# Six more down projections of a mixture-of-experts block as three rounded passes

### Which function is being tuned?

```python
router_logits = x @ gate_w
routing_weights, selected = jax.lax.top_k(router_logits, K)
routing_weights = jax.nn.softmax(routing_weights, axis=-1)
...
gate = jax.lax.ragged_dot(hidden_sorted, gate_proj_w, group_sizes)
up = jax.lax.ragged_dot(hidden_sorted, up_proj_w, group_sizes)
down = jax.lax.ragged_dot(jax.nn.silu(gate) * up, down_proj_w, group_sizes)
...
h = _layernorm(x, axis=-1) * (1 + cb) + sb
x = x + gb * _L0_ffn_ref(h, L0_ffn_gate_w, L0_ffn_gate_proj_w, L0_ffn_up_proj_w, L0_ffn_down_proj_w)
```

### What does the change do?

The down projections of groups 9 to 14 are split too; only group 15's stays a plain fp32 multiplication, the only folded one. ScalarE's high parts and VectorE's low parts of down weights follow two tables by iteration, and the four clamp steps all run in iteration 15 of VectorE's loop.

```diff
-SPLIT_DOWN = 9
+SPLIT_DOWN = 15
...
-FOLDED = 2
+FOLDED = 1
+HIGH_DOWN = {n: (n + 1,) for n in range(4, 10)} | {11: (11,), 12: (12,), 13: (13, 14)}
+LOW_DOWN = {n: (n,) for n in range(5, 9)} | {10: (9,), 12: (10,), 13: (11, 12), 14: (13, 14)}
...
-            pool.wait_ge(up_ready, EG - 2)
+            pool.wait_ge(up_ready, EG - 1)
...
-                if EARLY <= n + 1 < SPLIT_DOWN:
-                    high_down(n + 1)
+                for i in HIGH_DOWN.get(n, ()):
+                    high_down(i)
...
-                if EARLY <= n < SPLIT_DOWN:
-                    low_down(n)
-                if EG // 2 <= n < EG // 2 + CLAMP_STEPS:
-                    clamp_gate(1, n - EG // 2)
+                for i in LOW_DOWN.get(n, ()):
+                    low_down(i)
+                if n == EG - 1:
+                    for step in range(CLAMP_STEPS):
+                        clamp_gate(1, step)
...
             def contract(n):
-                folded = n >= EG - FOLDED
-                pe.wait_ge(down_loaded[n % PLACES], loads(n))
-                if folded:
-                    pe.wait_ge(down_gated, n - (EG - FOLDED) + 1)
+                pe.wait_ge(down_gated, n - SPLIT_DOWN + 1)
                 pe.wait_ge(ht_done, n + 1)
-                dst = tail_bank if folded else down_bank
                 for k in range(FT):
-                    last = nc.tensor.matmul(dst[:, 0:DIM], ht[n % 2][:, k, :], down[n % PLACES][:, k * DIM:(k + 1) * DIM],
-                                            start=(n == EG - FOLDED and k == 0),
-                                            stop=(n in (EG - FOLDED - 1, EG - 1) and k == FT - 1))
+                    last = nc.tensor.matmul(tail_bank[:, 0:DIM], ht[n % 2][:, k, :], down[n % PLACES][:, k * DIM:(k + 1) * DIM],
+                                            start=(n == SPLIT_DOWN and k == 0), stop=(n == EG - 1 and k == FT - 1))
```

More of the change, by code:

```diff
@@ L1207, in contract_split @@
                     cols = slice(k * DIM, (k + 1) * DIM)
-                    last = nc.tensor.matmul(down_bank[:, 0:DIM], ht_lo[n % 2][:, k, :], down_hi[n % EARLY][:, cols], start=False, stop=False)
+                    last = nc.tensor.matmul(down_bank[:, 0:DIM], ht_lo[n % 2][:, k, :], down_hi[n % EARLY][:, cols], start=False,
+                                            stop=(n == SPLIT_DOWN - 1 and k == FT - 1))
                 last.then_inc(down_done, 1)
             def contract(n):
-                folded = n >= EG - FOLDED
-                pe.wait_ge(down_loaded[n % PLACES], loads(n))
-                if folded:
-                    pe.wait_ge(down_gated, n - (EG - FOLDED) + 1)
+                pe.wait_ge(down_gated, n - SPLIT_DOWN + 1)
                 pe.wait_ge(ht_done, n + 1)
-                dst = tail_bank if folded else down_bank
                 for k in range(FT):
-                    last = nc.tensor.matmul(dst[:, 0:DIM], ht[n % 2][:, k, :], down[n % PLACES][:, k * DIM:(k + 1) * DIM],
-                                            start=(n == EG - FOLDED and k == 0),
-                                            stop=(n in (EG - FOLDED - 1, EG - 1) and k == FT - 1))
+                    last = nc.tensor.matmul(tail_bank[:, 0:DIM], ht[n % 2][:, k, :], down[n % PLACES][:, k * DIM:(k + 1) * DIM],
+                                            start=(n == SPLIT_DOWN and k == 0), stop=(n == EG - 1 and k == FT - 1))
                 last.then_inc(down_done, 1)
```

### What did one profiled run look like?

How to read it: one execution, slowest core, us unless ns; L and a number is a source line. 1 busy time by engine, 2 the same in 40 slices (tenths; PEclk the granted TensorE clock), 3 DMA queues, 4 the chain that set the end, 5 groups by cost and what they waited for, 6 DMA issues and landing times.

```text
span 156.8 us, 3263 instructions; the slowest of 8 cores (155.5 to 156.8 us)
## 1 busy us (share of the span) xinstructions
PE 151.1 (96%) x957; PEld 138.9 (89%) x957; DVE 96.1 (61%) x217; ACT 94.0 (60%) x168; POOL 65.7 (42%) x51
## 2 busy tenths in 40 slices
PE   6889999999999999999999999999999999999993
PEld 6778988898998889988898898999999999999981
DVE  0235555982057720577259946699999999973331
ACT  3534655669285695856687165996888667622220
POOL 2111093399999599999999100000000000009000
PEclk9999999999999999999999999999999999999999
DMA  2999999999994000399995008999999200000000
GB/s 50 188 299 323 334 342 328 336 339 324 350 341 188 4 2 0 96 350 289 297 335 211 0 6 199 265 327 326 333 336 357 80 0 0 0 4 0 0 0 33
DMA packets 8048, 29.76 MB, mean 190 GB/s; under 512 B 992, under 2 KB 1504, under 8 KB 7520
## 3 DMA queue, kind: packets, MB, share of 16 engines
q1 hardware_dynamic: 7744, 29.30, 57.9%
q10 hardware_dynamic: 288, 0.26, 0.7%
HBM read 29.43 MB, written 0.13 MB: 189 GB/s over the span
## 4 chain that ended last, share of the span: by engine, by line
PE 89%; DMA 6%; DVE 1%; SPq 1%; issue 1%; POOL 0%; DVEq 0%; POOLq 0%
PE bank L1173 7%; PE bank L1182 7%; PE bank L1174 7%; PE bank L1219 6%; DMA x_rest<-x 6%; PE bank L921 5%; PE bank L919 5%; PE bank L920 5%; PE bank L1017 5%; PE bank L1016 5%; PE bank L1023 5%; PE bank L966 5%; PE bank L997 4%; PE bank L1039 3%; PE bank L950 3%; PE bank L1195 3%
## 5 line engine op out<-in xcount | busy, mean ns | idle before, releaser
L467 POOL TENSOR_TENSOR down<-down,gates 128x768 f32<-128x768 f32 x2 | 3.6, 1833 | 54.2 <-PE bank L1182 54.2
L692 DVE TENSOR_TENSOR gu_lo<-gu,we_hi 128x768 fp32r<-128x768 f32 x24 | 25.8, 1084 | 0.0
L538 ACT ACTIVATE we_hi<-gu 128x768 fp32r<-128x768 f32 x32 | 25.3, 848 | 0.0
L1173 PE MATMUL bank<-we_hi,h_hi 128*128 128x384 f32 x64 | 23.3, 364 | 0.0
L1174 PE MATMUL bank<-gu_lo,h_hi 128*128 128x384 f32 x64 | 21.6, 338 | 0.0
L877 DVE SCALAR_TENSOR_TENSOR hidden<-bank,routing,silu_g 128x96 f32<-128x96 f32 x64 | 15.7, 307 | 7.4 <-PE bank L1182 6.4
L397 POOL TENSOR_TENSOR probs<-probs,row_inv 128x512 f32<-128x512 f32 x16 | 16.3, 1045 | 4.7 <-DVE row_inv L715 4.6
L1182 PE MATMUL bank<-we_hi,h_lo 128*128 128x384 f32 x64 | 16.5, 338 | 0.0
L493 ACT ACTIVATE probs<-bank,neg_max 128x512 f32<-128x512 f32 x16 | 11.0, 687 | 7.5 <-DVE neg_max L710 7.5
L719 DVE TENSOR_TENSOR pt_lo<-bank,pt_hi 128x512 fp32r<-128x512 f32 x16 | 10.8, 688 | 7.5 <-ACT pt_hi L501 7.4
L419 POOL TENSOR_TENSOR gu_lo<-gu,we_hi 128x768 fp32r<-128x768 f32 x8 | 14.6, 1845 | 0.0
(11 more groups left out here) (139 smaller groups left out, 346.7 us busy)
## 6 DMA issues: line engine op xcount, KB each, us to landing
gu<-experts SPq DMA_DIRECT2D x16, 768.0 KB, 13.9
down<-experts SPq DMA_DIRECT2D x16, 384.0 KB, 13.8
wqk<-wqk SPq DMA_DIRECT2D x8, 512.0 KB, 10.2
wvo<-wvo SPq DMA_DIRECT2D x4, 1024.0 KB, 8.7
wmod_b<-wmod SPq DMA_DIRECT2D x1, 768.0 KB, 8.7
wmod_shift_a<-wmod SPq DMA_DIRECT2D x1, 256.0 KB, 5.6
wmod_scale_a<-wmod ACTq DMA_DIRECT2D x1, 256.0 KB, 5.8
x_rest<-x SPq DMA_DIRECT2D x1, 256.0 KB, 7.4
```

The lines of the kernel that those rows point to most:

```text
L538: nc.scalar.activation(we_hi[n % EARLY][:, part, :], gu[n % PLACES][:, part, :], ACT.Copy).then_inc(we_hi_done[part], 1)
L692: nc.vector.tensor_tensor(gu_lo[n % PLACES][:, part, :], gu[n % PLACES][:, part, :], we_hi[n % EARLY][:, part, :].bitcast(F32), ALU.subtra ...
L1173: nc.tensor.matmul(bank_cols, h2_hi[:, c, :], we_hi[n % EARLY][:, part, cols], start=(c == 0), stop=False)
```

### What were the times without the change?

| | us |
|---|---|
| median of 3 runs | 158.33 (158.17 to 158.9) |
| the profiled execution | 158.32 |
| its span, slowest core (core 7) | 156.8 |
| spans of the 8 cores | 155.5 to 156.8 |
| TensorE matmul busy | 151.1 (96%) |
| VectorE busy | 96.1 (61%) |
| ScalarE busy | 94.0 (60%) |
| GpSimd busy | 65.7 (42%) |
| granted TensorE clock, core 7 | 1.0 of full speed |

### What did the forecast say?

TensorE was taken to bound the stage; six split projections save it 1.44 us, but waiting for VectorE leaves 0.4 us at the last transposes plus 0.24 behind them, so 0.65 us reach the end: 157.65 us, range 156.8 to 158.2.

### Did it help?

The kernel needs nearly the same time, 0.39% more.

| | before | after |
|---|---|---|
| median of 22 runs each, us | 158.52 | 159.20 |
| ratio after / before | | 1.0039, 95% interval 1.0020 to 1.0058 |
| span of the profiled execution, slowest core, us | 156.8 | 157.2 |
| spans of the 8 cores, us | 155.5 to 156.8 | 155.9 to 157.2 |
| VectorE busy, us | 96.1 | 104.3 |

The kernel became slower, by 0.4%. The ratio leaves out the few runs in which one core was slower at a slightly lower granted clock; the medians are over all runs. It is alike on all eight cores to 0.03 us, and it grew by 0.30 us.

A forecast was written before the change was run, and what follows sets the result against it.

The forecast's parts named there:

- What the split saves: TensorE's down projections of groups 9 to 14: each 0.24 us cheaper when split, 6 x 0.24 = 1.44 us less work.
- Where VectorE falls behind: VectorE up to iteration 13: added subtractions and ht_lo move the hidden product from 139.11 to near 140.7 us.
- The first wait: TensorE before group 10's projection: group 10's low part is ready about when wanted, a stall of some 0.3 us.
- the time of the last transposes: TensorE waits for VectorE's last product, ending at 150.6; last transposes start at 150.65 us, 0.4 us earlier than before.
- The end: Behind the last transposes: group 14's split projection gives 0.24 us more; GpSimd's fold and down_bank's gating fit beside the last projections.
- Sum: Whole kernel: 0.65 us of the 1.44 us saved reach the end, giving 157.65 us.
- The slower case: Iterations 12 to 15: VectorE's queue slips a further 1.5 us; last product and GpSimd's fold hold TensorE; 159.2 us, slower 0.05.

### Why was the prediction wrong?

The main cause of the slower time: VectorE, given a subtraction and an `ht_lo` more for each of six groups, fell behind from iteration 10 of the expert loop on, and TensorE waited for it for 1.67 us, more than the 1.40 us that the split projections save. The run that shows it left the four clamp steps out, made group 10's low part one iteration earlier and held GpSimd's fold back: with all six groups still split, TensorE waited nowhere, and the stretch from group 9's transposes to the last addition fell from 22.19 us in the kernel before to 20.79 us. The changed kernel has 22.49 us; 20.79 + 0.65 (wait before group 10's projection) + 1.02 (wait before the last transposes) gives 22.46.

- **What the split saves** was said to be 6 x 0.24 = 1.44 us of TensorE time. Right: 1.40 us, the 22.19 us less the 20.79.
- **Where VectorE falls behind** was right: the product of group 12 was to begin 1.6 us later in the expert loop and did, and both waits were foreseen, one for group 10's low part and one for the last product before the last transposes.
- **The first wait** was put at 0.3 us and was 0.65. Group 10's low part ended at 140.94 us and the projection started at 141.19: 0.25 us pass from VectorE's end to TensorE's start, which the sum left out. The other 0.1 us was not located.
- **The step that failed is the time of the last transposes.** They were to start 0.4 us earlier than before and started 0.5 us later, counted from group 9's (19.49 us against 19.00; the forecast amounts to 18.59). The 0.9 us come from small terms that a queue with slack does not show. The last `ht_lo` ahead of the clamp began 1.11 us after the product before it and not 0.90, 0.2 us; it has to wait for transposes that the first wait had made later, and in the run without that wait it was 0.90. The four clamp steps took 1.72 us from the first to the next instruction (148.65 to 150.37), where 1.4 were put in, 0.3 us. Spread over iterations 8 to 11 they cost 1.1 us together. Done back to back, the third and the fourth need the result just before them, and the starts lie 0.40 and 0.53 us apart there; behind the fourth lie 0.17 us of idle time for which the trace names no wait, and whose cause stays open. And from the end of the last product to TensorE's start 0.36 us passed, where 0.05 were put in, 0.3 us. About 0.1 us is rounding.
- **The end** was right: behind the last transposes the stretch took 3.00 us and not 3.19, 0.19 us less where 0.24 was forecast. The last fold and the gating of `down_bank` delayed nothing.
- **Sum:** 0.65 us faster was forecast; the stretch shows 0.30 us slower, the ratio of 1.0039 about 0.6 us (0.3 to 0.9). What lies beyond the stretch stays open, inside that interval.
- **The slower case** that the forecast named, a queue that slips by a further 1.5 us and a fold that holds TensorE, was put at 159.2 us, the very median measured. That agreement is in part luck: the last transposes slipped by 0.9 us and not 1.5, the fold held nothing, and 0.3 us of the time were not located.

The clamp's place was a good suspect, and alone it does not explain the loss. With the clamp back in iterations 8 to 11 and GpSimd's fold held until the last up projection, the stretch was 22.50 to 22.56 us: the late wait vanished and the early one grew from 0.65 to about 1.6 us. With group 10's low part one iteration earlier instead, the early wait vanished and most of it came back at the last transposes (22.18 to 22.27 us). One queue, two places to wait for it.

The loss is not bound to the six split groups, for the order of VectorE's program counts too. Both moves together were not run: the clamp steps in iterations 8 to 11, group 10's low part one iteration earlier, the fold held back. An estimate: in the run with that low part early VectorE's product of group 11 ended 6.51 us after group 9's transposes (148.06 from 141.55). With 1.1 us of clamp steps ahead of it and 0.36 us to TensorE's start, group 11's transposes would come at 7.97 us, where without a wait they come at 7.01. Without the late steps no later wait follows from the same rows, so the stretch would be about 20.8 + 1.0 = 21.8 us, 0.4 us below the kernel before.

What the late clamp does do: it keeps GpSimd's fold away from VectorE's last low parts, since the fold waits for the gate. With the clamp moved back alone the fold overlapped them, a pair of low parts took 3.33 us and not 1.82, and the stretch grew to 23.1 to 23.2 us.

### What carries over to other kernels?

When work moves from the engine that bounds a stage to one that is already busy without a gap, add up the second engine's queue to the end of the kernel; an early wait removed there mostly comes back later (0.42 of 0.65 us here) unless the queue gets shorter. Near break-even, count the hand-over from one engine's end to the other's start (0.25 and 0.36 us here) and the gaps in a chain of dependent small instructions (1.7 us against 1.1 for four, part of it unexplained), since an engine with slack hides both. And before idle GpSimd is given work, see which VectorE instructions it would run beside.

### What did the runs show of the hardware?

VectorE's subtractions of two SBUF tensors and GpSimd's instructions on SBUF tensors took turns and did not share: beside a GpSimd instruction a `gu_lo` of 0.94 us took 1.73 and 2.15 us and ended 0.82 us after it, and GpSimd's own took 2.90 us where alone such an instruction takes about 1.8. VectorE's `ht_lo` (0.54 us), with one input from PSUM, was not held. So moving six subtractions of 0.87 us from VectorE to GpSimd, which had been idle, made the stretch no shorter than 22.33 us, against 22.49 with them on VectorE. The Trainium skill, "SBUF — State Buffer", section "SBUF: two separate sides", calls the shared port pair "an **exclusive lock**, not a bandwidth split"; the durations here agree.
